# Loading the expert weights after the small ones, and splitting them inside the first global loop, in a two-layer transformer kernel

## The chip, the cores and the metric

The kernel runs on one core of one Trainium2 chip. The time is device microseconds of that core for one launch, the median of several runs. The engines are named as the profile names them: PE multiplies matrices, PEld loads its weights, DVE is VectorE, ACT is ScalarE, POOL is GpSimd, SP is SyncE, which only issues DMAs here.

## The reference

Sixteen sequences of 512 tokens with 128 features go through two layers. Cut to what matters:

```python
xn = layernorm(x)
x = x + L0_attn(xn) + L0_ffn(xn)
xn = layernorm(x)
x = x + L1_attn(xn) + L1_ffn(xn)

def L0_attn(x):   # 16 heads of 8 features, 4 key/value heads
    x = x + global_latent_attn(rmsnorm(x, norm1_w))   # causal, k and v through a latent of 32
    return x + local_gqa_attn(rmsnorm(x, norm2_w))    # window of 32 keys

def L0_ffn(x):    # 8 experts of 512, two per token, and a shared one
    out = sum(combine[:, e] * (gelu(x @ w1[e] + b1[e]) @ w2[e] + b2[e]) for e in range(8))
    return out + gelu(x @ ws1 + bs1) @ ws2 + bs2

def L1_attn(x):   # one head of 128, causal
def L1_ffn(x):    # 8 experts of 256 with room for 256 tokens each over the whole batch;
    # tokens beyond an expert's room are dropped
```

## The kernel before, in words

All five engines run programs that are written out by hand and meet only at semaphores. Each engine works strictly in its own order, so a late instruction holds up everything behind it on its engine.

**Set-up.** SP issues the input `x` of sequence 0 and then 28 loads (`FIRST_LOADS`), all on one semaphore `weights_in`. ACT, DVE, PE and POOL each begin by waiting for all 28. Among the 28 are the small attention weights, the constants (1,000 KB), and also what only the experts of layer 0 need: `w1` (2,048 KB, staged in the tile `hid`), `ws1` (256 KB), the biases (staged in `rot`), 960 KB of zero rows into the scratch `xs_d` and a table of dump slots into `slot_d`. The last five are the layer-1 attention weights, `router` and `router_b`. Then come `w2` and zero rows for the output on other semaphores.

The expert weights `w1` are used as a sum of two float16 parts. ACT makes the high part with one copy over 128x4608 (`w1_hi`, L637, the first thing it does), DVE the low part (`w1_lo`, L880) after it. DVE's set-up is a chain in which each step waits for the one before: casts, memsets and the norm-scaled weights (L850 to L878, some of them waiting for PE's transposes), `w1_lo` (L880), the bias and delta tiles (L881 to L885), a memset of the tile `xs` (L886), and six small ones (L887 to L892). PE waits for the end of this chain (`SETUP_B`, 34 steps) before its main program, and DVE's own main program stands behind it.

**Main loop.** For k from -1 to 17 each engine runs `segment_a(k)` and then `segment_b(k)`. Segment a has 40 units of the global attention of sequence k, segment b 24 units of the local attention of sequence k-1; the experts, the norms, layer 1 and the transposes of neighbouring sequences are woven in at fixed unit numbers i. In `segment_b(-1)` only sequence 0 is prepared: DVE normalizes it, PE turns it (L1540), ACT copies the result (`turned`, L773), PE projects it (L1555), ACT copies the projection (L684, L685), DVE applies the rotary factors and stacks the heads, PE turns the heads (L1547), ACT copies them (`QKT_g`, L689). Then the first global loop, `segment_a(0)`, begins.

In the global loop PE writes scores into a ring of four banks (`scores_g`, mask products L1478 and score products L1482), ACT turns them into probabilities (L649), PE multiplies by the values (L1498). When a block of 128 queries is done, PE transposes its sums (`turn_sums`, L1520), DVE divides (`divide`, L1126 and L1127), PE turns the result (`turn_out`, L1527), DVE copies it (`oT_copy`, L1132) and PE projects it (L1534). For block 0 these are at i = 6, 7, 9, 10 and 12, for block 1 at i = 14, 15, 17, 18 and 20. Beside this POOL scatters the tokens of sequence 0 into `xs_d` with eight indirect DMAs (L572), SP reads them back sorted (L526), and PE turns them for the experts from i = 34 (L1417). The first use of the split weights is at the end of the segment (`hidden_shared`, L1439, `hidden`, L1426 and L1429).

**Tail.** POOL's last scatters (L592) enter the tokens of the last sequence into the slot table `slot_d` in DRAM. SP stores the output of the last sequence (L546) once DVE has added it up (`finish`, L1209), and then loads `slot_d` into the tile `table` (L550). DVE makes the indices from it (L1349 to L1352), POOL gathers the tokens of all experts of layer 1 with 16 indirect DMAs (L622), and after that adds the results into the output, two indirect DMAs per expert, each pair after the one before has landed (L631).

## Time and profile before

| What | Value |
|---|---|
| median of 3 runs | 2013.51 us (2012.9 to 2017.65) |
| profiled execution, its own time | 2011.5 us |
| its span, first to last instruction | 2009.7 us |
| mean granted TensorE clock | 0.961 |
| PE busy | 1741.1 us, 87% |
| ACT busy | 1311.6 us, 65% |
| DVE busy | 1106.2 us, 55% |
| POOL busy | 540.7 us, 27% |
| chain that ended last, by engine | PE 75%, ACT 11%, issue 6%, DVE 4%, DMA 1% |

PE is busy for nine tenths of the time in nearly every fortieth of the span, except for the first one and the last ones. A share of the whole span says nothing about these ends, so they are read by the timeline (instructions in order of time), by windows (busy time in chosen stretches, with granted clock and the busy share of the DMA engines) and by the chain of work that ended last.

### The profile page before, as it was taken

The numbers are of one execution on the slowest core, as the hardware profiler recorded it, in microseconds if no ns is written. First come the engines' busy times: TensorE is split into PE (matmuls) and PEld (weight loads), VectorE is DVE, ScalarE is ACT, GpSimd is POOL, SyncE is SP. The second block draws the span as 40 slices with busy tenths as digits, with TensorE's granted clock in tenths as the row PEclk, the third lists the DMA queues.
The fourth block names the chain that finished last, engine by engine and source line by source line (L and its number), as shares of the span: only waits on it lengthen the run. The fifth ranks groups of instructions, "written<-read, shape, count | busy, mean of one in ns | idle before, by whom it ended". The sixth has DMA issues, their size and how long they took to land.

```text
span 2009.7 us, 41290 instructions
## 1 busy us (share of the span) xinstructions
PE 1741.1 (87%) x13574; PEld 1126.5 (56%) x13574; DVE 1106.2 (55%) x4381; ACT 1311.6 (65%) x2521; POOL 540.7 (27%) x548
## 2 busy tenths in 40 slices
PE   0689898999999898999989898999989898998652
PEld 0265656656565656656565655656565655656342
DVE  3454555656556665656556565656556565635432
ACT  1557676767767676767767676776767676764420
POOL 0201224232131324232131324232131324230354
PEclk9999999999999999999999999999999999999866
DMA  6101010101001010101101010101101010100312
GB/s 172 36 12 46 23 51 22 52 21 45 27 21 48 28 51 22 53 21 38 34 22 48 27 51 22 53 21 33 37 22 50 27 47 21 52 16 27 88 27 21
DMA packets 119025, 77.18 MB, mean 38 GB/s; under 512 B 18001, under 2 KB 111642, under 8 KB 118810
## 3 DMA queue, kind: packets, MB, share of 16 engines
q1 hardware_dynamic: 103722, 55.58, 9.7%
q0 software_dynamic: 15104, 18.97, 3.6%
q8 instruction: 122, 2.00, 0.4%
q14 instruction: 77, 0.63, 0.1%
HBM read 40.89 MB, written 35.73 MB: 38 GB/s over the span
## 4 chain that ended last, share of the span: by engine, by line
PE 75%; ACT 11%; issue 6%; DVE 4%; DMA 1%; POOL 1%; SPq 1%; POOLq 0%; ACTq 0%; DVEq 0%
PE bank L1498 11%; PE bank L1429 10%; PE bank L1449 9%; PE bank L1482 6%; PE bank L1478 5%; ACT probs L649 4%; PE bank L1520 4%; PE bank L1462 3%; PE bank L1599 3%; PE bank L1426 3%; PE bank L1439 2%; PE bank L1534 2%; PE bank L1612 2%; PE bank L1547 2%; PE bank L1527 2%
## 5 line engine op out<-in xcount | busy, mean ns | idle before, releaser
L649 ACT ACTIVATE probs<-bank,lift 128x512 f32<-128x512 f32 (+2 forms) x1024 | 589.4, 638 | 143.5 <-PE bank L1482 140.2
L563 POOL TENSOR_TENSOR small<-small,consts 128x4 f32<-128x4 f32 x64 | 65.6, 1025 | 1113.5 <-DVE small L937 441.1
L1449 PE MATMUL bank<-w,hid 128*128 x1920 | 255.6, 279 | 0.3 <-DVE acc L1114 0.3
L1449 PEld LDWEIGHTS bank<-w,hid 128*128 128x128 f32 x1920 | 231.3, 192 | 33.0 <-issue 32.9
L1429 PE MATMUL bank<-xsT_hi,w_parts 128*128 128x128 f16 x1920 | 219.7, 224 | 0.4
L675 ACT ACTIVATE hid<-bank 128x512 f32<-128x512 f32 x240 | 142.6, 601 | 111.3 <-PE bank L1429 110.9
L1429 PEld LDWEIGHTS bank<-xsT_hi,w_parts 128*128 x1920 | 173.1, 98 | 42.7 <-issue 3.9
L1429 PE MATMUL bank<-xsT_lo,w_parts 128*128 128x128 f16 x960 | 193.0, 221 | 0.0
L1498 PE MATMUL bank<-probs,V_g 128*32 128x512 f32 x1280 | 172.2, 610 | 0.0
L1478 PE MATMUL bank<-masks,ident 128*128 128x384 f16 (+2 forms) x640 | 165.5, 340 | 5.7 <-ACT probs L649 3.5
L572 POOL DMA_INDIRECT xs_d<-xn,slotn x128 | 141.8, 1108 | 44.4 <-issue 44.4
L583 POOL DMA_INDIRECT yg<-y_d,slotn x128 | 137.3, 1073 | 38.1 <-issue 37.9
L1126 DVE RECIPROCAL rden<-bank 96x16 f32<-96x16 f32 (+2 forms) x160 | 40.3, 252 | 191.5 <-PE bank L1520 190.8
L1520 PE MATMUL bank<-consts,oparts 128*96 128x128 f32 (+2 forms) x640 | 106.3, 291 | 38.6 <-ACT oparts L661 36.8
L1482 PE MATMUL bank<-QKT_g 32*128 32x512 f16 x640 | 124.8, 389 | 14.8 <-ACT QKT_l L689 11.9
L592 POOL DMA_INDIRECT slot_d<-entry,slot x128 | 127.5, 996 | 37.1 <-issue 37.1
L1035 DVE TENSOR_TENSOR xsT_lo<-turned,xsT_hi 128x512 f16<-128x512 f32 x64 | 42.2, 659 | 156.1 <-ACT turned L671 156.1
L1132 DVE COPY oT<-bank 128x96 f32<-128x96 f32 (+2 forms) x160 | 41.9, 262 | 116.9 <-PE bank L1527 84.2
L1520 PEld LDWEIGHTS bank<-consts,oparts 128*96 128x96 f32 (+2 forms) x640 | 67.2, 133 | 67.5 <-issue 61.6
L1426 PE MATMUL bank<-delta,bias 128*128 128x512 f16 x240 | 93.2, 389 | 7.6 <-DVE xsT_lo L1035 7.6
L1429 PEld LDWEIGHTS bank<-xsT_lo,w_parts 128*128 x960 | 95.3, 99 | 0.0
L1482 PEld LDWEIGHTS bank<-QKT_g 32*128 32x128 f16 x640 | 30.1, 91 | 114.7 <-issue 56.2
(250 smaller groups left out, 3395.7 us busy)
## 6 DMA issues: line engine op xcount, KB each, us to landing
xs<-xs_d SPq DMA_DIRECT2D x16, 960.0 KB, 5.4
y_d<-yo SPq DMA_DIRECT2D x48, 256.0 KB
x<-x_dram SPq DMA_DIRECT2D x16, 256.0 KB, 2.8
xn_d<-xn SPq DMA_DIRECT2D x16, 256.0 KB, 2.8
out_dram<-out_sb SPq DMA_DIRECT2D x16, 256.0 KB, 2.3
y_d<-yo SPq DMA_DIRECT2D x16, 192.0 KB
hid<-in_L_ffn_w_dram SPq DMA_DIRECT2D x1, 2048.0 KB
xs_d<-xn,slotn POOLq DMA_INDIRECT x128
```

The lines of the kernel that those rows point to most:

```text
L572: g_scattered.inc(nc.gpsimd.indirect_dma_start(xs_d, bass.IndirectOffsetOnAxis(ap=slotn[:, s % 2, k * T + t:k * T + t + 1], axis=0), xn[:, ...
L583: y_gathered.inc(nc.gpsimd.indirect_dma_start(yg[:, k, t, :], None, y_d, bass.IndirectOffsetOnAxis(ap=slotn[:, s % 2, k * T + t:k * T + t ...
L592: l_scattered.inc(nc.gpsimd.indirect_dma_start(slot_d, bass.IndirectOffsetOnAxis(ap=slot[:, k, t:t + 1], axis=0), entry[:, k, t, :], None, ...
L649: evac.inc(nc.scalar.activation(probs[:, unit % (3 * KVH), 0:n], b[:, 0:n], ACT.Exp, bias=lift[:, 0:1], scale=ATT_SCALE))
L675: evac.inc(nc.scalar.activation(hid[:, hid_slot(n), :], b[:, :], ACT.Gelu, scale=1.0 / W1_SCALE))
L1426: nc.tensor.matmul(b[:, :], bias[:, bass.ds(at[n], P)], delta[:, :], start=True, stop=False)
L1429: ins = nc.tensor.matmul(b[:, c * P:(c + 1) * P], w[:, bass.ds(at[n] * HC + c * P, P)], xh[:, g % 2, k * P:(k + 1) * P], start=False, stop ...
L1449: ins = nc.tensor.matmul(ybank[:, k * P:(k + 1) * P], hid[:, hid_slot(n), c * P:(c + 1) * P], w2[:, bass.ds(at[n] * HC + c * P, P)], start ...
L1478: nc.tensor.matmul(dst[d], ident16[:, :], masks16[:, m, at0:at0 + nq].unsqueeze(1).to_broadcast([P, J, nq]), start=True, stop=False)
L1482: filled.inc(nc.tensor.matmul(dst[d], QKT[rows, J, k_off:k_off + P], QKT[rows, 0:J, q0:q0 + nq], start=not mask, stop=True))
L1498: pv.inc(nc.tensor.matmul(obank[VROWS * g:VROWS * (g + 1), 0:J * nq], V[:, vblk, g, :], probs[:, (unit + g) % (3 * KVH), 0:J * nq], start= ...
L1520: ins = nc.tensor.transpose(misc[0:nq, j * P:(j + 1) * P], oparts[:, n % 2, j * nq:(j + 1) * nq], ident)
```

## The change

It does three things.

1. The loads are in another order and on two semaphores. 19 loads (constants, attention weights, router) come first on `weights_in`; the nine that only the experts and the scratch tables need come after them on a new one, `ffn_in`.
2. The split of the expert weights is taken out of the set-up. ACT makes `w1_hi` in `segment_b(-1)` behind the copies of the projection, DVE makes `w1_lo`, the biases and `delta` in `setup_experts()`, in `segment_a(0)` at i = 11. PE waits for that before its first product with these weights, POOL waits for `ffn_in` before its first scatter. Three memsets (`xs`, `ids`, `slotn`) are gone.
3. SP loads the slot table ahead of the last output store instead of behind it.

Cut to its core:

```diff
-FIRST_LOADS, SECOND_LOADS, EXPERT_LOADS = 28, 3, 4
+FIRST_LOADS, FFN_LOADS, SECOND_LOADS, EXPERT_LOADS = 19, 9, 3, 4
-LN_STEPS, SETUP_A, SETUP_B = 14, 13, 34
+LN_STEPS, SETUP_A, SETUP_B, SETUP_C = 14, 13, 25, 31
@@ block.sync @@
             load(gate_b[:, :], a["L0_ffn_gate_b"].partition_broadcast(P))
-            load(w1[:, 0:E * HID]..., a["L0_ffn_w1"]...)
-            load(w1[:, E * HID:(E + 1) * HID], a["L0_ffn_ws1"])
-            ... (b1 twice, bs1, xs_d, b2, bs2, slot_d)
             load(l1_raw[:, 0, :], a["L1_attn_w_q"])
             load(l1_raw[:, 1, :], a["L1_attn_w_k"])
             load(l1_raw[:, 2, :], a["L1_attn_w_v"])
             load(router[:, :], a["L1_ffn_router_w"].rearrange("e d -> d e"))
             load(router_b[:, :], a["L1_ffn_router_b"].partition_broadcast(P))
+            load(w1[:, 0:E * HID]..., a["L0_ffn_w1"]..., ffn_in)
+            load(w1[:, E * HID:(E + 1) * HID], a["L0_ffn_ws1"], ffn_in)
+            ... (b1 twice, bs1, xs_d, b2, bs2, slot_d, all on ffn_in)
...
                 if has(k):
                     store_y(k, 0)
+                if k == seqs + 1:
+                    sp.wait_ge(l_scattered.sem, l_scattered.per * seqs)
+                    sp.dma_start(table[:, :, :], slot_d.rearrange("(c p) w -> p c w", p=P)).then_inc(table_in, 16)
                 if has(k - 2):
                     sp.wait_ge(l_out.sem, l_out.at(k - 2, 1))
                     out_stored.inc(sp.dma_start(out_by_seq[k - 2], out_sb[:, :, :]), 16)
             whole_counts()
-            sp.wait_ge(l_scattered.sem, l_scattered.per * seqs)
-            sp.dma_start(table[:, :, :], slot_d.rearrange("(c p) w -> p c w", p=P)).then_inc(table_in, 16)
@@ block.gpsimd, scatter_tokens @@
-                if s:
+                if s == 0:
+                    pool.wait_ge(ffn_in, FFN_LOADS * 16)
+                else:
                     pool.wait_ge(xs_loaded.sem, xs_loaded.at(s, 0))
@@ block.scalar @@
             act.wait_ge(weights_in, FIRST_LOADS * 16)
-            nc.scalar.activation(w1_hi, w1, ACT.Copy, scale=W1_SCALE).then_inc(setup_act, 1)
...
                         projected("proj_g", s + 1, 1, QK + 32 + E, copied_g)
+                        if s < 0:
+                            act.wait_ge(ffn_in, FFN_LOADS * 16)
+                            nc.scalar.activation(w1_hi, w1, ACT.Copy, scale=W1_SCALE).then_inc(setup_act, 1)
@@ block.vector @@
             setup(nc.vector.tensor_copy(wv1[:, :], bank[4][:, 0:P]))
-            v.wait_ge(setup_act, 1)
-            ... (w1_lo, five steps of bias and delta)
-            setup(nc.vector.memset(xs[:, :, :], 0.0))
-            setup(nc.vector.memset(ids[:, :], 0))
-            setup(nc.vector.memset(slotn[:, :, :], 0))
             setup(nc.vector.memset(before0[:, 0, :], 0.0))
...
+            def setup_experts():
+                v.wait_ge(ffn_in, FFN_LOADS * 16)
+                v.wait_ge(setup_act, 1)
+                setup(nc.vector.scalar_tensor_tensor(w1_lo, w1, W1_SCALE, w1_hi, ALU.mult, ALU.subtract))
+                ... (five steps of bias and delta)
...
                     if has(s) and i == 3:
                         place_tokens(s)
+                    if s == 0 and i == 11:
+                        setup_experts()
@@ block.tensor @@
                     load_ids(s)
+                    if s == 0:
+                        pe.wait_ge(setup_dve, SETUP_C)
                     hidden_shared(s, 0)
...
                 if s == 0:
+                    pe.wait_ge(ffn_in, FFN_LOADS * 16)
                     pe.wait_ge(w2_in, SECOND_LOADS * 16)
```

Three places show how it moves instructions. In these listings a name in brackets is a semaphore that the row waits for.

ACT, from its start to the first heads, before (`w_parts<-hid` is `w1_hi`):

```order
L637 ACT_TABLE_LOAD
L637 ACTIVATE w_parts<-hid 128x4608 [waits weights_in]
L773 ACTIVATE turned<-bank 128x512 [waits filled]
L774 ACTIVATE xnT_hi<-bank 128x512
L684 ACTIVATE qkv<-bank 128x400 [waits filled]
```

and with the change:

```order
L776 ACT_TABLE_LOAD [waits filled]
L776 ACTIVATE turned<-bank 128x512 [waits weights_in]
L777 ACTIVATE xnT_hi<-bank 128x512
L687 ACTIVATE qkv<-bank 128x400 [waits filled]
L688 ACTIVATE qn<-bank 128x320
L687 ACTIVATE qkv<-bank 128x400 [waits filled]
L688 ACTIVATE qn<-bank 128x320
L786 ACTIVATE w_parts<-hid 128x4608 [waits ffn_in]
L692 ACTIVATE QKT_g<-bank 128x5x128 [waits filled] x4
```

The copy over 128x4608 has moved behind the projection's copies, and the table load, which stood unconditioned at the very start, is now attached to the first turned tile and waits for PE.

DVE in the first global loop, between the copy of block 0 (`oT`) and the division of block 1 (`rden`, `otok`), before:

```order
L1132 COPY oT<-bank 128x128 [waits oturn]
L1126 RECIPROCAL rden<-bank 128x16 [waits osummed]
L1127 TENSOR_TENSOR otok<-bank,rden 128x4x4x8 [waits vec]
L1132 COPY oT<-bank 128x128 [waits oturn]
L1068 TENSOR_SCALAR gwn<-gd 128x4 [waits gate_exp]
```

and with the change:

```order
L1140 COPY oT<-bank 128x128 [waits oturn]
L895 SCALAR_TENSOR_TENSOR w_parts<-hid,w_parts 128x4608 [waits setup_act,ffn_in]
L896 MEMSET bias 128x512 [waits setup_dve]
L897 TENSOR_SCALAR bias<-rot 4x1024 [waits setup_dve]
L898 TENSOR_SCALAR bias<-rot 4x1024 [waits setup_dve]
L899 SCALAR_TENSOR_TENSOR bias<-rot,bias 4x1024 [waits setup_dve]
L900 CAST delta<-consts 128x512 [waits setup_dve]
L1134 RECIPROCAL rden<-bank 128x16 [waits osummed,setup_dve]
L1135 TENSOR_TENSOR otok<-bank,rden 128x4x4x8 [waits vec]
L1140 COPY oT<-bank 128x128 [waits oturn]
```

Six instructions stand where none stood, ahead of the division of block 1.

SP at its end, before:

```order
L531 DMA xn_d<-xn 128x4x128 [waits l_normed]
L546 DMA out_dram<-out_sb 128x4x128 [waits l_out]
L550 DMA table<-slot_d 128x16x2 [waits l_scattered]
```

and with the change:

```order
L532 DMA xn_d<-xn 128x4x128 [waits l_normed]
L547 DMA table<-slot_d 128x16x2 [waits l_scattered]
L550 DMA out_dram<-out_sb 128x4x128 [waits l_out]
```

The table's load has changed places with the last store.

## Rows read from the trace of the kernel before

**Rows 1.** The chain that ended last, 0 to 75 us: start, length, what.

```profile
22.97 4.67 DMA router_b<-in_L_ffn_router_b_dram
```

**Rows 2.** Timeline of SP's DMA issues: start us, us, engine line op out<-in xcount.

```profile
7.90 0.43 SPq L470 DMA_DIRECT2D hid<-in_L_ffn_w_dram  x1
...
14.08 7.43 SPq L470 DMA_DIRECT2D pr<-in_L_attn_w_q_dram  x1
```

**Rows 3.** Window of 1 us while SP issues: busy of PE, PEld, DVE, ACT, POOL; PEclk, DMA share, GB/s.

```profile
8.00:9.00 1.00, 0.00 (x0) 0.00 (x0) 0.00 (x0) 0.00 (x0) 0.00 (x0) 1.00 0.12 12
```

**Rows 4.** Timeline of ACT and DVE in the set-up.

```profile
27.67 4.04 ACT L637 ACTIVATE w_parts<-hid 128x4608 f16<-128x4608 f32 x1 [25.66 <-DMA router_b<-in_L_ffn_router_b_dram]
...
35.08 4.96 DVE L880 SCALAR_TENSOR_TENSOR w_parts<-hid,w_parts 128x4608 f16<-128x4608 f32 x1
...
43.41 0.43 DVE L885 CAST delta<-consts 128x512 f16<-128x512 f32 x1
...
46.32 0.07 DVE L889 MEMSET before<- 128x8 f32 x1
...
46.90 0.87 DVE L913 BATCH_NORM_STATS2 stats<-x 128x6 f32<-128x128 f32 x4
```

**Rows 5.** Timeline from the first turned tile to the first mask product.

```profile
51.77 0.60 ACT L773 ACTIVATE turned<-bank 128x512 f32<-128x512 f32 x1 [20.06 <-PE bank L1540]
...
65.96 1.30 ACT L689 ACTIVATE QKT_g<-bank 128x640 f16<-128x640 f16 x2 [9.63 <-PE bank L1547]
...
69.17 1.04 PE L1478 MATMUL bank<-masks,ident 128*128 128x512 f16 x2 [0.86 <-ACT QKT_g L689]
```

**Rows 6.** Timeline of the first global loop, where DVE's new block stands.

```profile
81.80 0.29 DVE L1132 COPY oT<-bank 128x128 f32<-128x128 f32 x1 [1.87 <-PE bank L1527]
...
85.83 0.26 DVE L1126 RECIPROCAL rden<-bank 128x16 f32<-128x16 f32 x1 [3.75 <-PE bank L1520]
...
87.04 0.33 PE L1527 MATMUL bank<-consts,otok 128*128 128x128 f32 x1
...
88.16 2.43 ACT L649 ACTIVATE probs<-bank,lift 128x512 f32<-128x512 f32 x4 [0.74 <-PE bank L1482]
...
90.04 0.38 SPq L526 DMA_DIRECT2D xs<-xs_d  x1
...
101.25 0.66 PE L1417 MATMUL bank<-consts,xs 128*128 128x128 f32 x4
```

**Rows 7.** Timeline of the tail (in brackets: idle before, and what ended it).

```profile
1930.79 0.69 DVE L1209 TENSOR_TENSOR out_sb<-out_sb,xl 128x512 f32<-128x512 f32 x1 [2.92 <-ACT out_sb L807]
...
1935.01 0.17 DVE L1349 TENSOR_SCALAR tclip<-table 128x16 f32<-128x16 f32 x1 [3.53 <-DMA table<-slot_d]
...
1936.32 1.06 POOL L622 DMA_INDIRECT hid<-xn_d,gather_at  x1 [12.53 <-issue]
...
1956.10 1.01 POOL L622 DMA_INDIRECT hid<-xn_d,gather_at  x1 [0.30 <-issue]
```

**Rows 8.** Line L592 from 1900 to 1940 us: time to landing.

```profile
DMA to landing us min/median/max: 2.1/2.1/2.2
```

**Rows 9.** Timeline of ACT: a table load ahead of another function.

```profile
104.77 1.28 ACT L679 ACT_TABLE_LOAD   x1
```

**Rows 10.** Windows of 1 us in the first global loop, PE alone: busy, PEclk, DMA share, GB/s.

```profile
94.00:95.00 1.00, 1.00 (x6) 0.50 0.61 153
...
98.00:99.00 1.00, 1.00 (x10) 1.00 0.00 0
```

**Rows 11.** Timeline, late in the run: a long scatter of POOL and DVE beside it.

```profile
1622.45 1.95 POOL L572 DMA_INDIRECT xs_d<-xn,slotn  x1 [0.30 <-issue]
1622.61 0.47 DVE L972 TENSOR_TENSOR t<-qkv,consts 128x320 f32<-128x320 f32 x1
```

**Rows 12.** The page, DMA issues: count, KB each, us to landing.

```profile
xs<-xs_d SPq DMA_DIRECT2D x16, 960.0 KB, 5.4
```

**Rows 13.** Window of 1 us in the tail, all engines.

```profile
1925.00:1926.00 1.00, 1.00 (x6) 0.94 (x5) 0.35 (x2) 0.58 (x1) 0.00 (x0) 0.50 0.00 0
```

More of the change, by code:

```diff
@@ L381, in program @@
         weights_in = sem("weights_in")
+        ffn_in = sem("ffn_in")
         w2_in = sem("w2_in")
@@ L486, in _ @@
             load(gate_b[:, :], a["L0_ffn_gate_b"].partition_broadcast(P))
-            load(w1[:, 0:E * HID].rearrange("p (e h) -> p e h", e=E), a["L0_ffn_w1"].rearrange("e d h -> d e h"))
-            load(w1[:, E * HID:(E + 1) * HID], a["L0_ffn_ws1"])
-            for row in (0, 32):
-                load(stage_b[row:row + HC, :].rearrange("c (e p) -> c e p", p=P), a["L0_ffn_b1"].rearrange("e (c p) -> c e p", p=P))
-            load(bs1[:, :], a["L0_ffn_bs1"].rearrange("(c p) -> p c", p=P))
-            load(xs_d[:, :], a["zero_rows"][0:NT * P, :])
-            load(b2[0:E, :], a["L0_ffn_b2"])
-            load(b2[E:E + 1, :], a["L0_ffn_bs2"].rearrange("(o d) -> o d", o=1))
-            load(slot_d.rearrange("(c p) w -> p c w", p=P), a["shape_constants"][:, CONST["dump"][0]:CONST["dump"][1]].rearrange("p (c w) -> p c w", w=2))
             load(l1_raw[:, 0, :], a["L1_attn_w_q"])
@@ L500, in _ @@
             load(router_b[:, :], a["L1_ffn_router_b"].partition_broadcast(P))
+            load(w1[:, 0:E * HID].rearrange("p (e h) -> p e h", e=E), a["L0_ffn_w1"].rearrange("e d h -> d e h"), ffn_in)
+            load(w1[:, E * HID:(E + 1) * HID], a["L0_ffn_ws1"], ffn_in)
+            for row in (0, 32):
+                load(stage_b[row:row + HC, :].rearrange("c (e p) -> c e p", p=P), a["L0_ffn_b1"].rearrange("e (c p) -> c e p", p=P), ffn_in)
+            load(bs1[:, :], a["L0_ffn_bs1"].rearrange("(c p) -> p c", p=P), ffn_in)
+            load(xs_d[:, :], a["zero_rows"][0:NT * P, :], ffn_in)
+            load(b2[0:E, :], a["L0_ffn_b2"], ffn_in)
+            load(b2[E:E + 1, :], a["L0_ffn_bs2"].rearrange("(o d) -> o d", o=1), ffn_in)
+            load(slot_d.rearrange("(c p) w -> p c w", p=P), a["shape_constants"][:, CONST["dump"][0]:CONST["dump"][1]].rearrange("p (c w) -> p c w", w=2), ffn_in)
             w2_at = lambda e, n: w2[:, e * HID:(e + n) * HID].rearrange("p (k d) -> p k d", d=D)
@@ L878, in _ @@
             setup(nc.vector.tensor_copy(wv1[:, :], bank[4][:, 0:P]))
-            v.wait_ge(setup_act, 1)
-            setup(nc.vector.scalar_tensor_tensor(w1_lo, w1, W1_SCALE, w1_hi, ALU.mult, ALU.subtract))
-            setup(nc.vector.memset(bias[:, :], 0.0))
-            setup(nc.vector.tensor_scalar(bias[0:HC, :], stage_b[0:HC, :], W1_SCALE, None, ALU.mult))
-            setup(nc.vector.tensor_scalar(bias[32:32 + HC, :], stage_b[32:32 + HC, :], W1_SCALE, None, ALU.mult))
-            setup(nc.vector.scalar_tensor_tensor(bias[32:32 + HC, :], stage_b[32:32 + HC, :], W1_SCALE, bias[32:32 + HC, :], ALU.mult, ALU.subtract))
-            setup(nc.vector.tensor_copy(delta[:, :].rearrange("p (c n) -> p c n", n=P), const("delta").unsqueeze(2).to_broadcast([P, HC, P])))
-            setup(nc.vector.memset(xs[:, :, :], 0.0))
-            setup(nc.vector.memset(ids[:, :], 0))
-            setup(nc.vector.memset(slotn[:, :, :], 0))
             setup(nc.vector.memset(before0[:, 0, :], 0.0))
@@ L893, in _ @@
             assert step[0] == SETUP_B
+            def setup_experts():
+                v.wait_ge(ffn_in, FFN_LOADS * 16)
+                v.wait_ge(setup_act, 1)
+                setup(nc.vector.scalar_tensor_tensor(w1_lo, w1, W1_SCALE, w1_hi, ALU.mult, ALU.subtract))
+                setup(nc.vector.memset(bias[:, :], 0.0))
+                setup(nc.vector.tensor_scalar(bias[0:HC, :], stage_b[0:HC, :], W1_SCALE, None, ALU.mult))
+                setup(nc.vector.tensor_scalar(bias[32:32 + HC, :], stage_b[32:32 + HC, :], W1_SCALE, None, ALU.mult))
+                setup(nc.vector.scalar_tensor_tensor(bias[32:32 + HC, :], stage_b[32:32 + HC, :], W1_SCALE, bias[32:32 + HC, :], ALU.mult, ALU.subtract))
+                setup(nc.vector.tensor_copy(delta[:, :].rearrange("p (c n) -> p c n", n=P), const("delta").unsqueeze(2).to_broadcast([P, HC, P])))
+                assert step[0] == SETUP_C
             def pick(chained, k, oh):
```

## The prediction

> **What bounds the kernel now.** The change leaves the work of the steady loops alone and touches the two ends, so the ends are what I read. First the chain of work that ended last, from 0 to 75 us: it hangs on the landing of `router_b`, the last of the 28 loads, issued at 22.97 and landed 4.67 us later, at 27.64 [rows 1]. The timeline of SP shows why so late: `w1` is issued at 7.90, and the first layer-1 weight stands in its issue from 14.08 for 7.43 us, behind the large and finely cut transfers [rows 2]. In the window from 8 to 9 us, just before `w1` flows, the DMA engines are busy for 0.12 only [rows 3]: what was issued until then has drained, so it is the issuing, not bandwidth, that sets when the small loads land. Then the set-up: DVE goes from 27.67 (with ACT) to 46.90, of which 35.08 to 46.32 is the split, the biases and the memsets [rows 4]. Nothing else hides it; the first turned tile comes at 51.77, the first mask product at 69.17 [rows 5]. In the first global loop PE and ACT alternate closely: ACT idles 0.74 us for PE soon after block 1 is turned [rows 6]. In the tail DVE is free at 1931.48 (1930.79 and 0.69) and then waits 3.53 us for the table; POOL's 16 gathers follow, each with 0.30 us of issue before it, the last at 1956.10, and then the additions [rows 7].
>
> **The sum, part by part.**
>
> *Earlier start.* `w_q` takes the place of `w1` at 7.90, and `router_b` comes four issues later. In the kernel before, `w_q`'s issue ended at 21.51 [rows 2] and `router_b`'s began at 22.97 [rows 1] with three issues between, 0.48 us each; so `router_b` is issued at about 9.8. With the same 4.67 us to landing [rows 1] that gives 14.5 instead of 27.64: **13.2 us** earlier. Early bound of the landing: an issue of 0.8 us and 2.1 us, the landing of a small scatter [rows 8], gives 12.7 and a gain of 15. Late bound: if the stall of 7.43 us met it here too, 21.9 and a gain of 5.8 [rows 2]. I take 14.5, because then as now `router_b` goes into a queue that has just drained and has large loads behind it.
>
> *Shorter set-up chain.* What stood between 35.08 and 46.90 was 11.82 us; only the four small steps from 46.32 on remain, 0.58 us. That is **11.2 us** less [rows 4]. PE, ACT and POOL all waited for it, so all of it counts: DVE's main program begins at 22.5 instead of 46.90. The dropped memsets leave nothing late.
>
> *The table load.* ACT's function table was loaded at the very start, under no wait. In the new order the load waits for PE's first transposes and stands ahead of the copy `turned`, on which PE's projection waits. A table load takes 1.28 us [rows 9]: **1.3 us** lost. Bounds: 0, if it runs ahead of the wait after all, and 1.3.
>
> *The high part.* ACT takes 4.04 us for it [rows 4]. ACT idles 9.63 us before the heads at 65.96 [rows 5], so the copy fits with 5.6 us to spare, if `ffn_in` has come. In the new time that gap is about 33 to 43. The nine loads go out from 10.7 on; in the kernel before, the same transfers kept the queue from 7.90 until `w_q` could go out at 21.5, 13.6 us [rows 2], which puts them at 25 to 28. Nothing lost; if they came at 41 only, it would be 2 us.
>
> *The block on DVE in the global loop.* It starts behind the copy of block 0, at 82.09 in old time [rows 6]. Its six steps took from 35.08 to 43.84, **8.8 us** [rows 4], so DVE is free at 90.9. The division of block 1 began at 85.83; now it begins at 90.9, and its two instructions of some 0.3 us make `otok` ready at 91.5. PE comes to `turn_out` of block 1 at 87.04 [rows 6] and works in order, so it stands until about 91.7: **4.6 us**. Who else is late: ACT, whose scores run out, so it can't cover the stall. DVE's gate weights come next on DVE, but PE uses them only at i = 30. POOL's scatters and SP's read of `xs` at 90.04 don't wait for DVE, and `xs` is used at 101.25 [rows 6]. Bounds: 0, if PE and ACT won it back, which their close alternation speaks against; 5.1 (90.9 less 85.83), if PE had been waiting for the division already. I stay near the upper one.
>
> *The clock.* From 94 to 95 us PE ran at 0.50 of full speed, which is 1.2 GHz, right after a pause; from 98 to 99 it had 2.4 GHz again [rows 10]. The stall of 4.6 us will bring another such fall, of 3 to 4 us. It costs half of that at most, and less where PE waits for ACT anyway: **0.8 us**, between 0 and 3.2 (two falls). The Trainium skill has a rule that speaks against this change: TensorE: Matmul & The Clock Gate, section on HAM oscillation, says that pauses of PE send it back to the lower clock, each time they come. This trace agrees in kind; by the rule alone the sum would carry one whole fall at full price, 1 us more.
>
> *POOL beside DVE.* An instruction of 4.96 us with two inputs in SBUF now runs on DVE beside POOL's scatters. Late in the run a scatter took 1.95 us while DVE had such instructions, and DVE's took their 0.47 [rows 11]: POOL paid and DVE did not. If POOL stands for the whole 4.96, `xs` is read at 95.0 and lands 5.4 us later [rows 12], at 100.4, before 101.25 and the 4.6 us on top. Nothing lost.
>
> *The tail.* The entries' last scatter ends before 1924, and lands in 2.1 us [rows 8]; with at most 3.5 us for the table's own load that is 1929.5. DVE is free at 1931.48. So the indices start there and not at 1935.01: **3.5 us** gained, passed on by POOL's gathers, which begin 1.3 us behind the first index step and run without pause [rows 7]. Bounds: 3.53, since DVE's own end is next; 0, if something else holds the gathers.
>
> Sum: -13.2 -11.2 +1.3 +4.6 +0.8 -3.5 = **-21.2 us**. The profiled execution's own time of 2011.5 becomes 1990.3; the median of the runs shown stands 2.0 above it, so the median becomes **1992.3 us**.
>
> **Rivals.**
>
> *Late landing.* `router_b` meets the stall behind `router`'s single elements and `w1`: landing at 21.9. For it: 7.43 us of issue [rows 2]. Against: the queue is nearly empty at that time [rows 3]. The gain shrinks by 7.4: 1999.7 us.
>
> *The block is covered.* PE and ACT win back the 4.6 and the 0.8 us in the rest of the loop: 1986.9. Against: ACT has no store of work at 88.16 [rows 6].
>
> *DVE waits for POOL.* Each of the two steps of the block with two SBUF inputs first waits for the scatter in progress, up to 1 us, and PE's stall grows by as much: 1994.3. Against: DVE kept its 0.47 us [rows 11]. The Trainium skill (SBUF — State Buffer, Who interferes with whom) says that of such a pair whichever comes second is blocked outright.
>
> *The tail gives nothing.* The gathers are held by something else than the table: 1995.8. Against: DVE's 3.53 us name the table [rows 7].
>
> *Slower.* PE stays at 1.2 GHz after the stall. In the tail it did so while its window was full of matmuls [rows 13]. At that level each us of full-speed work takes up to 1 us more, so the 21.2 us are gone after 21 us of such work, and after 27 the kernel is slower by over 6 us. If it lasted from 87.04 until 149, the end of the next local loop, with PE at work nine tenths of it, it would be 56 us: 2048. Against: in the same loop the clock came back within 4 us [rows 10].
>
> **How the numbers follow.** Forecast 0.63, late landing 0.15, DVE waits 0.08, block covered 0.07, tail gives nothing 0.05, slower 0.02. The predicted time is the likeliest case, 1992. Its own bounds reach from 1986 (early landing, no table load in the path, no clock fall) to 1997; the range takes in the late landing as well and ends at 2000. What a measurement of this kernel can tell from no change is about 0.3%, 6 us. Late landing and an idle tail together would still gain 10 us, so only the slower case and unnamed mishaps lie beyond: faster 0.96, same 0.02, slower 0.02.
>
> **What the profile would show.** Right: `router_b` issued near 9.8 and landed near 14.5; DVE's first statistics near 22.5; a table load of 1.28 us just ahead of `turned`; the copy over 128x4608 on ACT before the heads, with no wait for it; DVE's block behind the first `oT`; PE idle 4.6 us ahead of the second transpose of `otok`; the first index step right behind DVE's last addition. Wrong: a landing beyond 17 us, heads that wait for ACT's long copy, a stall of PE over 6 us, `xs` so late that PE waits for it, or a low clock over many microseconds after the stall.

## The result, and the profile after

| | before | after |
|---|---|---|
| median | 2013.2 us (4 runs, 2011.71 to 2017.65) | 1990.7 us (4 runs, 1986.82 to 1994.34) |
| profiled execution, its own time | 2011.5 us | 1994.34 us |
| its span | 2009.7 us | 1992.5 us |
| mean granted TensorE clock | 0.961 | 0.955 |

The ratio is 0.9884, with a 95% interval of 0.986 to 0.9909: 22.5 us less by the medians, where 21.2 was forecast and 1992.3 expected. The profiled execution of after stands 3.6 us above the median of its kernel, that of before 1.7 us below; so the two traces differ by 17.2 us only.

The first timeline is SP's from 7.9 us on and, among it, the first instruction of DVE and PE, which waited for the small loads. A row is start, duration, engine (SPq is SP's DMA queue), line, operation, tiles; in brackets the idle time before it and what ended it.

```profile
7.91 0.43 SPq L471 DMA_DIRECT2D pr<-in_L_attn_w_q_dram  x1
...
9.81 0.58 SPq L471 DMA_DIRECT2D router_b<-in_L_ffn_router_b_dram  x1
...
12.57 0.23 DVE L856 CAST ident<-consts 128x128 f16<-128x128 f32 x1 [12.57 <-DMA router_b<-in_L_ffn_router_b_dram]
...
16.65 7.59 SPq L471 DMA_DIRECT2D w<-in_L_ffn_ws_dram  x1
```

`router_b` is issued at 9.81, and has landed at 12.57, 2.8 us later; before, it was issued at 22.97 and took 4.67 us [rows 1]. The issue of over 7 us that once held the small loads back [rows 2] is still there, but it is that of the layer's second weights now, for which nobody waits at that time.

The same view of DVE and ACT in the set-up shows the shorter chain, the table load, the high part, and the heads:

```profile
20.60 0.88 DVE L921 BATCH_NORM_STATS2 stats<-x 128x6 f32<-128x128 f32 x4
...
25.54 1.28 ACT L776 ACT_TABLE_LOAD   x1 [25.54 <-PE bank L1550]
...
26.84 0.60 ACT L776 ACTIVATE turned<-bank 128x512 f32<-128x512 f32 x1
...
31.27 4.05 ACT L786 ACTIVATE w_parts<-hid 128x4608 f16<-128x4608 f32 x1
...
41.04 1.30 ACT L692 ACTIVATE QKT_g<-bank 128x640 f16<-128x640 f16 x2 [5.72 <-PE bank L1557]
```

The statistics that stood at 46.90 [rows 4] stand at 20.60, 26.3 us earlier. The copy `turned` has to wait for its table load behind PE, so the heads come at 41.04 instead of 65.96 [rows 5]: 24.9 us. The copy over 128x4608 has no wait in front of it, and ends 5.7 us before ACT is needed.

Then the piece in which the change puts work into the loop:

```profile
56.29 0.29 DVE L1140 COPY oT<-bank 128x128 f32<-128x128 f32 x1 [1.43 <-PE bank L1537]
56.48 0.97 POOL L576 DMA_INDIRECT xs_d<-xn,slotn  x1 [0.30 <-issue]
56.50 4.97 DVE L895 SCALAR_TENSOR_TENSOR w_parts<-hid,w_parts 128x4608 f16<-128x4608 f32 x1
...
57.76 4.56 POOL L576 DMA_INDIRECT xs_d<-xn,slotn  x1 [0.31 <-issue]
...
64.00 1.66 POOL L576 DMA_INDIRECT xs_d<-xn,slotn  x1 [0.30 <-issue]
...
65.30 0.26 DVE L1134 RECIPROCAL rden<-bank 128x16 f32<-128x16 f32 x1
65.60 0.29 DVE L1135 TENSOR_TENSOR otok<-bank,rden 128x128 f32<-128x128 f32 x1
65.94 0.47 PE L1537 MATMUL bank<-consts,otok 128*128 128x128 f32 x1 [3.65 <-DVE otok L1135]
...
67.84 1.26 ACT L652 ACTIVATE probs<-bank,lift 128x512 f32<-128x512 f32 x2 [5.93 <-PE bank L1492]
```

DVE's block runs from 56.50 to 65.3. PE stands for 3.65 us ahead of its second transpose of `otok`, and ACT, out of scores, for 5.93. POOL's scatter beside the long instruction takes 4.56 us instead of 0.97. The windows show the clock (length of the window, PE's busy time and instructions, granted clock, DMA share, GB/s):

```profile
58.00:60.00 2.00, 0.81 (x7) 1.00 0.10 33
60.00:61.00 1.00, 1.00 (x9) 0.89 0.00 0
61.00:64.00 3.00, 1.29 (x8) 0.50 0.07 22
64.00:66.00 2.00, 0.06 (x1) 0.50 0.10 33
66.00:68.00 2.00, 2.00 (x6) 0.50 0.20 66
68.00:71.00 3.00, 3.00 (x12) 0.50 0.17 54
71.00:73.00 2.00, 1.91 (x18) 0.99 1.02 302
```

It falls to 1.2 GHz just before 61, after two microseconds (58 to 60) in which PE was busy for 0.81 us, and so before the stall, which begins at 62.3. It is back at 71: ten microseconds, of which PE worked through the last five without a gap. Before, the clock in this loop fell and was back within 4 us [rows 10]. The turned `xs` is reached at 80.91, where it was 101.25 [rows 6]: 20.3 us. Of the 24.9 us at the heads, 4.6 are lost in the loop.

In the tail:

```profile
1910.34 0.36 SPq L547 DMA_DIRECT2D table<-slot_d  x1
...
1917.35 0.69 DVE L1217 TENSOR_TENSOR out_sb<-out_sb,xl 128x512 f32<-128x512 f32 x1 [4.12 <-ACT out_sb L813]
1917.96 0.17 DVE L1359 TENSOR_SCALAR tclip<-table 128x16 f32<-128x16 f32 x1
...
1919.27 1.06 POOL L626 DMA_INDIRECT hid<-xn_d,gather_at  x1 [10.10 <-issue]
```

The table is loaded 7 us ahead of the last addition, and the first index step follows that addition at once: 0.61 us after its start, where it was 4.22 [rows 7]. That is 3.6 us, and it reaches the end of the kernel: from the first index step to the end of the span it is 74.5 us, and was 74.7.

Between the two ends the traces drift. The last addition comes 13.4 us earlier, not 20.3. The stretch from the turned `xs` to the last addition has the same work in every kernel of this document, and took 1829.5 us before and 1836.4 after. In the other traces it took between 1827.8 (the table load behind the store) and 1838.5 us (the changed kernel a second time), most often 1834. So a single trace carries some 10 us of chance, and it goes with the falls of the clock: added up over windows of some 4 us, the clock stood at 1.2 GHz for 98 us of that stretch in the trace of 1827.8, for 106 before, 126 after and 132 in the trace of 1838.5. One of the falls is at the end of the first local loop, in windows of after:

```profile
158.00:160.00 2.00, 1.24 (x10) 0.94 0.21 66
160.00:162.00 2.00, 1.58 (x10) 0.50 0.00 0
...
166.00:168.00 2.00, 2.00 (x15) 0.85 0.00 0
```

and at the same place of the program in before, with PE about as idle (1.71 of 4 us; after, 1.55 of the 4 us up to 160), and no fall:

```profile
176.00:178.00 2.00, 1.21 (x13) 1.00 0.28 89
178.00:180.00 2.00, 1.08 (x10) 1.00 0.14 43
```

For this reason each experiment below is read by two things: the medians with their intervals, and the times of its trace up to the turned `xs`, which repeat better: 80.91 and 80.93 in two traces of the changed kernel (and, with a longer fall of the clock, 83.64 in experiment 3, which has the same head).

Two things have to be known to read these heads. The first is that the granted clock of the profile is no guide ahead of its first fall or rise. PE's pair of mask products takes 1.03 us at 44 us and 0.60 at 54, here in the second trace of the changed kernel (in after 1.04 and 0.59):

```profile
44.22 1.03 PE L1488 MATMUL bank<-masks,ident 128*128 128x512 f16 x2 [0.86 <-ACT QKT_g L692]
...
54.10 0.60 PE L1488 MATMUL bank<-masks,ident 128*128 128x512 f16 x2
```

and yet the windows around 44 us show full clock. In experiment 5 the first of these pairs takes 1.04 us too, and there the windows show 0.50. First after, then experiment 5:

```profile
45.00:46.00 1.00, 1.00 (x4) 1.00 0.00 0
```

```profile
45.00:46.00 1.00, 1.00 (x4) 0.50 0.00 0
```

So by the lengths of its products PE starts slowly in all fourteen traces, whatever the column says, and reaches full speed 11 to 15 us behind the heads; in the four traces whose column shows 0.50 there, it rises when the products get short. When it does so is chance, and moves the first copy `oT` between 14.6 and 16.0 us behind the heads.

The second is what the loop takes from that copy to the turned `xs`. It is 17.9 us in the four traces (experiments 1, 8, 11 and 12) that have neither the block at i = 11 nor a fall of the clock there, 19.5 before and in experiment 5, each with a fall of 3.4 us there, and 24.6 in after. So by an estimate from these lengths such a fall costs 1.5 us, and in after the block costs 6.7 against a loop without one: 3.65 of waiting, and some 3 for ten microseconds at the lower clock.

### The profile page after: what moved, and what is told of

The parts are those of the page before. It is cut to its first block, busy times and chain, and to the rows that moved or that the text cites. A ratio compares the mean times of both kernels' runs of the same rounds, so it can differ in the third digit from the quotient of the medians.

```text
span 1992.5 us, 41290 instructions
## 1 busy us (share of the span) xinstructions
PE 1744.8 (88%) x13574; PEld 1127.8 (57%) x13574; DVE 1105.2 (55%) x4378; ACT 1310.8 (66%) x2521; POOL 545.3 (27%) x548
## 3 DMA queue, kind: packets, MB, share of 16 engines
HBM read 40.89 MB, written 35.73 MB: 38 GB/s over the span
## 4 chain that ended last, share of the span: by engine, by line
PE 76%; ACT 11%; issue 6%; DVE 4%; DMA 1%; POOL 1%; SPq 0%; POOLq 0%; ACTq 0%; DVEq 0%
PE bank L1508 11%; PE bank L1439 10%; PE bank L1459 9%; PE bank L1492 7%; PE bank L1488 5%; ACT probs L652 4%; PE bank L1530 4%; PE bank L1472 3%; PE bank L1609 3%; PE bank L1436 3%; PE bank L1449 2%; PE bank L1544 2%; PE bank L1622 2%; PE bank L1557 2%; PE bank L1537 2%
## 5 line engine op out<-in xcount | busy, mean ns | idle before, releaser
L576 POOL DMA_INDIRECT xs_d<-xn,slotn x128 | 146.5, 1145 | 44.4 <-issue 44.4
```

The lines of the kernel that those rows point to most:

```text
L576: g_scattered.inc(nc.gpsimd.indirect_dma_start(xs_d, bass.IndirectOffsetOnAxis(ap=slotn[:, s % 2, k * T + t:k * T + t + 1], axis=0), xn[:, ...
```

## The experiments

Three groups of kernels ran, each beside runs of the kernel before on the same chip, whose medians were 2012.7 us (first four experiments), 2014.3 (next four) and 2009.9 (last four). Times of different groups aren't compared, but ratios are.

**1. The loads alone.** The new order of the loads, with both splits and the biases back in the set-up.

```diff
 act.wait_ge(weights_in, FIRST_LOADS * 16)
+act.wait_ge(ffn_in, FFN_LOADS * 16)
+nc.scalar.activation(w1_hi, w1, ACT.Copy, scale=W1_SCALE).then_inc(setup_act, 1)
...
+setup_experts()   # at the end of DVE's set-up
-                    if s == 0 and i == 11:
-                        setup_experts()
```

> The loads in their new order, but both parts of the split and the biases back in the set-up, ahead of everything else. My theory: the small loads land at 12.6 us as in the changed kernel, DVE gets as far as the end of wv at 20, and then all wait for ffn_in, which lands at 25 to 28; a table load (1.28), w1_hi (4.04) and DVE's block (8.8) follow, so DVE's first statistics come at about 41, against 46.9 before and 20.6 with the whole change. With the earlier table 3.5 us more: 2013.2 - 6 - 3.5 = 2004 us. Rival (the order of the loads is what brings the gain): under 1995. Rival (the nine loads land late, near 40): first statistics at 54, 2017 or more.

Measured: 2004.9 us, ratio 0.9963 (0.9948 to 0.9978). The timeline has ACT and DVE wait for the experts' loads:

```profile
28.02 1.28 ACT L642 ACT_TABLE_LOAD   x1 [28.02 <-DMA slot_d<-shape_constants_dram]
29.31 4.04 ACT L642 ACTIVATE w_parts<-hid 128x4608 f16<-128x4608 f32 x1
...
33.49 4.96 DVE L894 SCALAR_TENSOR_TENSOR w_parts<-hid,w_parts 128x4608 f16<-128x4608 f32 x1 [12.93 <-ACT w_parts L642]
```

The last of the nine loads has landed at 28.0, which the trace of after could not show, since nobody waited there. So the set-up's chain merely moves its wait from one set of loads to the other: the statistics come at 42.28, 4.6 us earlier than before (where the landing itself is 15.1 earlier), and with the tail's 3.6 the gain is 8.

**2. The split alone.** The old order of the loads on one semaphore, everything else as changed.

```diff
-FIRST_LOADS, FFN_LOADS, SECOND_LOADS, EXPERT_LOADS = 19, 9, 3, 4
+FIRST_LOADS, FFN_LOADS, SECOND_LOADS, EXPERT_LOADS = 28, 28, 3, 4
-act.wait_ge(ffn_in, FFN_LOADS * 16)
+act.wait_ge(weights_in, FFN_LOADS * 16)
```

> The old order of the loads on one semaphore, with the split moved into the first global loop. My theory: everything starts at 27.6, DVE's first statistics at 35.6, the rest as in the changed kernel: 15 us later than that one, 2006 us. The two parts alone (this one and the loads alone) then give less together than the whole change, since each leaves the other's wait in place. Rival (gains of the parts add up to the whole, 22.5 us): 2013.2 - 22.5 + 6 = 1997.

Measured: 2006.6 us, ratio 0.9974 (0.9961 to 0.9988). Its trace has the landing at 27.7 as before, the statistics at 35.73 (11.2 us earlier, the chain's term to the tenth) and the turned `xs` at 95.56. The gains of 1 and 2 are 8 and 6 us with the tail in both, the whole one 22.5. They don't add up, and the traces show on which side: alone, the new order gives 4.6 us of its 15.1 at the statistics, because the split behind them waits for the late loads, while the split alone gives its whole 11.2 there. Of these, 1.4 go again by the table load and 4.1 in the loop (39.4 us from the heads to `xs`, against 35.3), so that 5.7 reach `xs`; that price is paid once in the whole change too.

**3. The table load behind the last store again.**

```diff
-                if k == seqs + 1:
-                    sp.wait_ge(l_scattered.sem, l_scattered.per * seqs)
-                    sp.dma_start(table[:, :, :], ...).then_inc(table_in, 16)
...
             whole_counts()
+            sp.wait_ge(l_scattered.sem, l_scattered.per * seqs)
+            sp.dma_start(table[:, :, :], ...).then_inc(table_in, 16)
```

> The changed kernel with the slot table loaded behind the last store again. My theory: DVE's index step comes 3.5 us after its last addition instead of at once, and everything behind it moves along: 1990.7 + 3.5 = 1994.2 us. Rival (the gathers are held by something else): 1990.7.

Measured: 1995.3 us, ratio 0.9923 (0.9907 to 0.9938). The wait is back in its tail:

```profile
1911.47 0.69 DVE L1216 TENSOR_TENSOR out_sb<-out_sb,xl 128x512 f32<-128x512 f32 x1 [3.95 <-ACT out_sb L812]
1912.19 0.38 SPq L547 DMA_DIRECT2D out_dram<-out_sb  x1
1912.61 0.51 SPq L551 DMA_DIRECT2D table<-slot_d  x1
1915.74 0.17 DVE L1358 TENSOR_SCALAR tclip<-table 128x16 f32<-128x16 f32 x1 [3.58 <-DMA table<-slot_d]
```

The index step is again 4.27 us behind the addition's start, so the tail's term of 3.6 us is this load's. The times can't size it. The ratio is 0.0039 above that of the changed kernel, which would be 8 us, but the intervals (0.9907 to 0.9938, and 0.986 to 0.9909) just overlap, and against the changed kernel's second measurement (0.9911, experiment 9) it is 0.0012, or 2.4 us. The head of this kernel is the changed one's program, yet here the clock had not fallen before the stall: PE waited 4.31 us, the clock fell near the end of that wait and was low for 13.7 us (65.8 to 79.5), and the turned `xs` came at 83.64: 2.7 us of chance in the loop.

**4. The function's table loaded early**, by an activation over one column that waits for nothing but the small loads.

```diff
             act.wait_ge(weights_in, FIRST_LOADS * 16)
+            nc.scalar.activation(warm[:, :], norm1[:, 0:1], ACT.Copy)
```

> The changed kernel with a copy of one column put at the start of ACT's program, which draws the load of the function table to the very start. My theory: the copy of the first turned tile comes 1.28 us earlier against DVE's statistics, and so does all that follows: 1989.4 us, a difference that the traces show and the times may not. Rival (the load hides behind something): no shift of the first mask product.

Measured: 1989.4 us, ratio 0.9886 (0.9866 to 0.9905). The load runs at once, ahead of that wait:

```profile
0.72 1.28 ACT L642 ACT_TABLE_LOAD   x1 [0.72 <-PEq L1834]
```

In the trace `turned` comes at 25.50 instead of 26.84, and everything up to the heads is 1.3 us earlier. In the medians a microsecond can't be told from nothing, and isn't.

**5. The block in two later places of DVE's program**, where its trace had idle time: the low part at i = 26, the biases and `delta` at i = 31, as a function of their own.

```diff
-                    if s == 0 and i == 11:
+                    if s == 0 and i == 26:
                         setup_experts()
+                    if s == 0 and i == 31:
+                        setup_biases()
```

> The changed kernel with DVE's block taken apart: the low part (4.96 us) at i = 26, where DVE idled 6.0 us before the division of block 2, and the five small steps (3.6 us) at i = 31, where it idled 5.8 us. My theory: the stall of PE ahead of the second transpose of otok goes, and with it the ten microseconds at the lower clock: 4.6 us less, 1986.1 us. Rival (the stall moves to block 2, or the loss had another cause): 1990.7.

Measured: 1990.5 us, ratio 0.9887 (0.9872 to 0.9903), a miss by the median. But the trace up to the turned `xs` did what was expected: the low part at 63.80, no stall of PE behind it, the clock low for 3.4 us only (68.8 to 72.2), and `xs` at 76.28, 4.6 us earlier than in after. With two kernels of nearly the same time in different groups the question was left open, and experiment 10 repeats it beside the changed kernel.

**6. The low part computed twice**, to see a stall of double length.

```diff
+setup(nc.vector.scalar_tensor_tensor(w1_lo, w1, W1_SCALE, w1_hi, ALU.mult, ALU.subtract))
 setup(nc.vector.scalar_tensor_tensor(w1_lo, w1, W1_SCALE, w1_hi, ALU.mult, ALU.subtract))
```

> The changed kernel with the low part computed twice in a row at i = 11. My theory: PE's stall grows by the whole 5.0 us, since nothing else covers it: 1995.7 us, and a scatter of POOL is held up a second time for some 4.5 us. Rival (the path is elsewhere): under 1992. Rival (the read of the sorted tokens becomes the wait): 1998 or more.

Measured: 1997.5 us, ratio 0.9915 (0.9892 to 0.9938), where 1995.7 was expected; the interval just overlaps that of the changed kernel, so the size is read from the trace.

```profile
56.57 4.95 DVE L895 SCALAR_TENSOR_TENSOR w_parts<-hid,w_parts 128x4608 f16<-128x4608 f32 x1
...
57.72 4.64 POOL L576 DMA_INDIRECT xs_d<-xn,slotn  x1 [0.30 <-issue]
...
61.55 4.96 DVE L896 SCALAR_TENSOR_TENSOR w_parts<-hid,w_parts 128x4608 f16<-128x4608 f32 x1
62.67 4.69 POOL L576 DMA_INDIRECT xs_d<-xn,slotn  x1 [0.30 <-issue]
...
70.98 0.48 PE L1538 MATMUL bank<-consts,otok 128*128 128x128 f32 x1 [8.73 <-DVE otok L1136]
```

DVE's extra 4.98 us make PE's wait 5.08 us longer (8.73 against 3.65), and the clock is low from 61 to 78. The turned `xs` comes at 88.00, 7.1 us later than in after: the 5 us of DVE pass through whole, and some 2 us more go with the longer low clock (17 us, and 3.4 more at 81.5). It wasn't `xs`: SP read it at 73.27, and PE reached it without a wait. So what stands in that place of DVE's program is on the path at full price.

**7. The low part with one input**, `w1` scaled only; the kernel leaves out the subtraction of the high part.

```diff
-setup(nc.vector.scalar_tensor_tensor(w1_lo, w1, W1_SCALE, w1_hi, ALU.mult, ALU.subtract))
+setup(nc.vector.tensor_scalar(w1_lo, w1, W1_SCALE, None, ALU.mult))
```

> The changed kernel in which the low part is a scaled copy with one input instead of scaled input less high part, so the experts of layer 0 are computed with wrong weights; the length of the instruction stays the same kind (128x4608, float32 to float16). It asks what held POOL's scatter for 4.56 us in the changed kernel. If it was the second input in SBUF: all eight scatters now take 0.97 to 1.3 us. If it was any long instruction of DVE on SBUF: one of them again takes about as long as DVE's.

Its one run took 1987.3 us. It was meant to show whether the second SBUF input holds POOL's scatter:

```profile
56.45 2.55 DVE L895 TENSOR_SCALAR w_parts<-hid 128x4608 f16<-128x4608 f32 x1
56.51 3.32 POOL L576 DMA_INDIRECT xs_d<-xn,slotn  x1 [0.30 <-issue]
```

The scatter is held with one input too. But this form ran nearly twice as fast (2.55 us for the same elements), so it isn't just the other with an input less: the run shows that the second input isn't needed for the hold, and not what causes it in the changed kernel. It also tells what a shorter block does: 2.4 us less on DVE, PE's wait 1.15 instead of 3.65, the clock low for ten microseconds all the same, and the turned `xs` 1.9 us earlier (78.98).

**8. Experiments 4 and 5 together.**

> The two idle places for DVE's block and the early table load together. My theory: 4.6 and 1.3 us less than the changed kernel, since they lie one behind the other on the path: 1984.8 us. Rival (they overlap): 1986.

Measured: 1983.3 us, ratio 0.9846 (0.9827 to 0.9865). The turned `xs` comes at 73.11, 7.8 us earlier than in after, with no scatter held, no stall and no fall of the clock between 55 and 98 us. From the first `oT` to `xs` it takes 17.9 us instead of 24.6: the block in its two places costs nothing there.

**9 to 11. The changed kernel, the two places, and both again**, on one chip: the kernels of the run of after and of experiments 5 and 8, without an edit.

> The changed kernel once more, beside the next three on the same chip, since the executions of one program lie 5 to 8 us apart and the earlier kernels were timed in two groups. My theory: 1990.7 us, 22.5 us under the kernel before. It also asks how long the lower clock lasts after PE's stall in one more trace: the two so far (this kernel, and the one with the table behind the store, which is the same up to the tail) had 10 and 13.7 us. If the phase of the clock decides, the time from the first heads to the first turned tokens of the experts lies again between 39.9 and 42.6 us, and need not equal either.

> DVE's block in its two idle places, once more, beside the changed kernel. My theory: 4.6 to 7 us less than the changed kernel timed beside it, since in its trace the loop took 35.3 us against 39.9 and 42.6. Rival (what the loop gains is given back in the steady loops): within 1.5 us of the changed kernel, as the two medians of the separate groups were.

> The two idle places and the early table load, once more. My theory: 1.3 us less than the two places alone, 6 to 8 less than the changed kernel. If the 7 us between the two in the earlier times was chance of the clock, it shrinks to 1 to 3 us here.

| | median (range, runs) | ratio (95%) | turned `xs` | clock low, 56 to 98 us |
|---|---|---|---|---|
| changed | 1993.1 (1991.28 to 1996.55, 6) | 0.9911 (0.9891 to 0.9932) | 80.93 | 60.9 to 71.1 |
| two places | 1984.0 (1982.5 to 1987.67, 5) | 0.9866 (0.9843 to 0.9889) | 75.24 | 76.4 to 79.8 |
| both | 1986.0 (1979.27 to 1988.17, 5) | 0.9874 (0.985 to 0.9898) | 72.54 | none |

The changed kernel's second measurement gives 16.8 us by the medians, where the first gave 22.5; the intervals (0.986 to 0.9909, and 0.9891 to 0.9932) overlap by little.

Side by side the two places are 9 us faster than the changed kernel, with no run in common and intervals that don't meet; of that the trace up to `xs` shows 5.7, and the rest is of the size of the chance between traces. In the earlier groups the same two kernels had 0.9887 and 0.9884, no difference at all, so the sign rests on this group and on the traces of the loop. The early table is again 1.3 us in the trace, and in the medians this time 2 us on the wrong side. One row of the two places' trace tells why the block can't simply be called free there. The low part started at 62.66 in this run, and met a scatter that was due:

```profile
62.66 4.95 DVE L895 SCALAR_TENSOR_TENSOR w_parts<-hid,w_parts 128x4608 f16<-128x4608 f32 x1
...
62.83 5.62 POOL L576 DMA_INDIRECT xs_d<-xn,slotn  x1 [0.30 <-issue]
...
69.73 0.38 SPq L527 DMA_DIRECT2D xs<-xs_d  x1
...
75.24 0.63 PE L1432 MATMUL bank<-consts,xs 128*128 128x128 f32 x4 [1.58 <-DMA xs<-xs_d]
```

POOL's eighth scatter is held, SP reads `xs` late, and PE waits 1.58 us for it. In experiment 5 the same low part started at 63.80, when POOL was through, and nothing was held: there PE had reached full speed later, and all of the loop stood 1.1 us later. In experiment 11 the scatter began at 61.47 and the low part 0.15 us behind it, and nothing was held either. So a block on DVE can cost through POOL as well, and a few tenths of a microsecond of order between them decide it.

**12. Two queues for the first loads.** Experiment 8, with nine of the 19 small loads issued by ACT's queue.

```diff
         @block.scalar
         def _(act):
+            def load(dst, src):
+                act.dma_start(dst, src).then_inc(weights_in, 16)
+            load(wl_raw[:, 0:D], a["L0_attn_l_wq"])
...
+            load(router_b[:, :], a["L1_ffn_router_b"].partition_broadcast(P))
```

> The kernel of the two places and the early table load, with nine of the 19 first loads issued by ACT instead of SP. My theory, that the issuing of 0.48 us per load sets the landing: SP is done with its ten at 5.6 us, ACT with its nine at 5.1, the constants (1,000 KB) drain at about 7, so the last lands at about 9 instead of 12.6: 3.5 us less, 1980 us. Rival (bytes set it, or the two queues get in each other's way): landing at 12 or later and no gain.

Measured: 1982.1 us, ratio 0.9861 (0.9835 to 0.9886).

```profile
5.60 0.43 SPq L472 DMA_DIRECT2D router<-in_L_ffn_router_w_dram  x1
...
10.31 0.23 DVE L860 CAST ident<-consts 128x128 f16<-128x128 f32 x1 [10.31 <-DMA router<-in_L_ffn_router_w_dram]
```

Issuing is over at 6.03 instead of 10.4, but the landing only moves from 12.57 to 10.31. `router`, of single elements, now lands last and takes 4.3 us from the end of its issue: so here a transfer holds the start, not the issuing any more; whether `router`'s elements or the experts' loads issued right behind it make it that long wasn't tried. 2.3 us of the 3.5 hoped for came, and the heads stand 2.3 us earlier (37.43 against 39.68); 1.7 of them reach `xs` (70.88 against 72.54), the rest goes in the loop's slow start. The medians (1982.1 against 1986.0) point the same way but the intervals of the ratios overlap. By the medians of this group the last two variants are 24 and 28 us below the kernel before, and 7 and 11 below the changed one.

## Why the prediction was right, and where its terms were off

The forecast case is the one that came, in its sign, in its place and in its size: 22.5 us measured, 21.2 predicted, and 1990.7 us within 2 of the predicted time. The second measurement (experiment 9) gave 16.8, so that by the times alone the gain is known only to within some microseconds. The terms, one by one:

*Earlier start, 13.2 us:* 15.1 in the trace. The issue at 9.8 was right. The landing of 4.67 us taken from [rows 1] was too long: here it took 2.8. Why the same load took longer before isn't shown; both times large loads were issued right behind it. The early bound (12.7) was the right one, and the row of a small scatter's landing [rows 8] the better neighbour.

*Shorter set-up, 11.2 us:* right; both traces with it (after and experiment 2) show it to a tenth.

*The table load, 1.3 us:* right; it stood ahead of `turned` and waited with it, and experiment 4 took it away.

*The high part hidden:* right. Experiment 1 puts the landing of the nine loads at 28.0, the late end of "25 to 28"; ACT's copy began at 31.27, so 3 us were to spare.

*The stall of 4.6 us and the clock's 0.8:* the mechanism was right and the split was wrong. DVE's block took 8.8 us as summed. PE waited 3.65 us, not 4.6, because the clock had already fallen while it worked up to the stall, and it arrived late; where it fell only during the stall, in experiments 2 and 3, PE waited 4.31. But the low clock lasted ten microseconds, not 3 to 4 (6.8 in experiment 2 and 13.7 in 3). By the loop's lengths above that cost some 3 us, less the 1.5 that the fall of the kernel before had cost: 1.5 net, where 0.8 were summed. The stall and the clock together are 5.2 us from the first `oT` on, against the 5.4 of the sum, and 0.6 came back by chance ahead of it. The loop lost 4.6 us in all in two traces of the changed kernel and 7.3 in experiment 3, against 5.4 predicted. The words that failed are "another such fall, of 3 to 4 us"; the sign that the prediction itself names as wrong, a low clock over many microseconds after the stall, did show. The Trainium skill (TensorE: Matmul & The Clock Gate, HAM oscillation) agrees in kind, that a pause of PE costs clock each time it comes; here a pause of one length cost it in one trace and not in another (the windows at 158 and 176 above).

*POOL beside DVE, nothing:* right for the sum and right about who pays. DVE's instruction kept its length, 4.97 us beside a scatter and 4.96 before [rows 4], and POOL's was held. The slack ahead of `xs` covered that in the changed kernel, and no longer did in experiment 10.

*The tail, 3.5 us:* 3.6 in the trace, and 3.66 taken back in that of experiment 3.

Of the rivals, the late landing fell with 12.57; the covered block with PE's 3.65 and with experiment 6, where double work on DVE passed through whole; DVE waiting for POOL with its 4.97; the idle tail with the index step; and the slow clock that stays, because it ended after ten microseconds. Luck had a part in how near the number is. By the traces the ends gained 20.3 and 3.6, 24 us, where 21.2 were summed: the landing's 1.9, the loop's 0.8 and the tail's 0.1 all err to the same side. The medians show 22.5 once and 16.8 once, with some microseconds of chance in both. The 1.3 us between 22.5 and 21.2 are no measure of how good the terms were; the terms are.

What stays open: why the low clock around one stall lasts 6.8 us in one run, ten in another and 13.7 in a third, and why the same pause brings a fall or not. No experiment here steers it.

## What to carry to other kernels

When every engine begins by waiting for one semaphore, look at the order of issue behind it: here the small loads that feed the first chain cost half a microsecond of issue each, and the large ones ahead of them held SP's queue for 13.6 us. Taking the large loads out without taking the work on them out of the same chain gains little, since the chain then waits for them at that work: 4.6 us of 15.1. Taking the work out alone gains its own length, less what it costs in its new place. Where the removed work goes matters next: put it where the engine's own trace shows idle time longer than the work, and look at what the engines beside it have due in the same microseconds.

## What the runs showed of the hardware

- **A long DVE instruction holds an indirect DMA of POOL until it ends.** POOL's scatters that began while it ran took between 4.56 and 5.62 us instead of 0.97 (eight scatters in seven traces), and each ended 0.83 to 0.85 us after DVE's instruction did; also the 2.55 us form with one input (3.32). The scatter that had begun 0.02 us before DVE's instruction (56.48 against 56.50) took its 0.97 and held nobody. DVE was never slower for it. The Trainium skill (SBUF — State Buffer, Who interferes with whom) infers that a `tensor_tensor`, with two SBUF inputs, leaves descriptor generation alone; the SCALAR_TENSOR_TENSOR with two SBUF inputs here did not, and the measurement decides. Its rule that the one that comes first has the way, and the other stands, fits these rows for POOL's part; for DVE's it doesn't, which started 0.02 us behind a scatter and ran its 4.97 us unheld.
- **The low clock outlasts the pause, and its length doesn't follow the pause's.** It was at 1.2 GHz for ten microseconds around waits of 3.65, 3.70, 3.84 and 1.15 us, the last five of them in after with PE busy throughout, and for 6.8 and 13.7 us with waits of 4.31.
- **The profile's granted clock can be wrong at the start.** Until 11 to 15 us behind the heads PE's products took the time of the lower clock in all fourteen traces, where the column shows 1.00 in ten of them and 0.50, from 30 to 35 us on, in the other four.
- **The clock is the noise of this kernel.** The stretch of equal work between the two ends took 1827.8 to 1838.5 us in fourteen traces, with 98 to 132 us of it at the lower clock.
- **An automatic table load can take over a wait of the activation behind it.** Where ACT's first activation waits for two semaphores, the load of 1.28 us stood behind one of them, at 25.54 in after and at 28.02 in experiment 1, though ACT had been idle since the start. Where it waits for one, the load ran at 0.72, ahead of that wait: before, and in experiments 4, 8 and 11.
